# Flamingo block on 8 cores: batch 1's products for maxima all in pass 0, batch 0's packed ahead of it, the expert weights loaded in pass 1

## The chip, the cores and the metric

One Trainium2 chip, 8 cores, one program on all of them; each core works on 4 of the 32 batches (100 queries, 1,444 context rows each) and holds its own copy of the weights. No core talks to another. The metric is the device time of the slowest core, in microseconds (us); the median of three runs of the kernel before is 528.18 us.

## The reference, cut to what matters

Two layers, each a cross-attention and a feed-forward part, with residuals gated by a tanh:

```python
x = x + tanh(g_xattn[0]) * xattn0(layernorm(x), ctx)      # 16 heads of 8, softmax over 1444 keys
x = x + tanh(g_ffn[0])   * gated_experts(layernorm(x))    # 16 experts mix q, k, v; causal attention of 100x100
x = x + tanh(g_xattn[1]) * xattn1(layernorm(x), ctx)
x = x + tanh(g_ffn[1])   * moe_swiglu(x)                  # 8 experts, top 2, and a shared one
```

What the change touches is the attention: scores of each head against 1,444 keys, the exact maximum of each row of scores, `exp(score - max)`, and the product with the values.

## The kernel before, in words

The attention of a layer and batch is a *pass*; there are 8 (`PASSES`), four batches in layer 0 and the same four in layer 1. A pass works through 48 *units* (`UNITS`, the s of the code): in each, `score` (line 1043) multiplies packed bf16 parts of the keys (`Kp`) and the queries (`Qp`), ScalarE takes the exponential (line 637), and `weigh_values` (line 1057) multiplies by the values `V`. The row maxima are subtracted inside `score`, as three extra rows of `Qp` that meet rows of ones in `Kp`; so before pass j can begin, `Qp` needs the parts of the queries (line 453), `Kp` those of the keys (line 457), and the negated maxima (line 482). All three go out to DRAM and come back, all on one DMA queue that SyncE fills in program order: `write_queries` (line 473, waits for `q_split`), `write_keys` (line 463, waits for `k_split`), `pack` (lines 453 and 457, wait for `q_out` and `k_out`), and `shift_rows` (lines 480 and 482, the first waits for `m_split`, the second for the first to have landed).

The maxima come from a second product at fp32r, `Qm` by `k_r` (line 963): 13 tiles of 128 rows, three products a tile, 39 in all (`MAXES`). Of each three, ScalarE takes a rectified difference (line 617), VectorE a maximum (line 723) and a fused add and maximum (line 727). When all 39 are read, VectorE reduces them to `mmax` (line 731), TensorE transposes that (kind "T", line 967), and VectorE makes the three bf16 parts `mT` (lines 741 to 745, `m_split`).

Steps run from -2 to 8. Step j is pass j together with the preparation of later ones: `prep(step)` is the batch two ahead and `coming(step)` the one next. For prep the kinds are K (key projection, three thirds), X and Q (query projection) and N (the first 12 products for maxima, `EARLY`); for coming V (values), M (the other 27 products) and T. Steps -2 and -1 have no pass of their own: they are the start. Each kind has a place s in the step (`OTHERS`, `_slot_users`), `place` changes it for some steps, and `users_of` sorts them. TensorE, ScalarE and VectorE all go through that one list in order; the results pass through four PSUM slots in rotation, and a product must wait until the slot's last user has been read. In TensorE's program the scores of unit s come ahead of the list's entries for s.

The keys take one more way. ScalarE puts them into `k32` (line 572), VectorE rounds them to `k_r` (lines 707 and 710) and to bf16 (line 711), GpSimd makes the two lower bf16 parts (lines 512, 514 and 517, nine operations a batch), which `k_split` announces. `high_keys` of the next batch waits on VectorE for `k_out`, that is, for the keys written by line 463 to have landed; it stands at s = 6 of a step (22 in step -1, from `SECOND_LATER`). GpSimd also spreads the queries into `Qm` (line 525) as soon as VectorE has them (line 754); for batches 0 and 1 that comes ahead of the splits.

The program has two blocks here. In the first, SyncE issues the loads (lines 402 to 416) and clears `qscr` in DRAM (line 416); the other engines begin the second when SyncE has issued the last of them. `write_queries(0)` waits for that clear to land. The expert weights (`f0_w`, line 412) are first read in step 2.

## Time and profile before

| | |
|---|---|
| runs | 526.59, 528.18, 529.08 us, median 528.18 |
| profiled execution | 524.56 us, of which the span of the slowest core is 522.7 us; the cores' spans lie between 516.6 and 522.7 us |
| busy on core 0 | TensorE 440.1 us, VectorE 348.6, ScalarE 303.3, GpSimd 151.5 |
| first scores of pass 0 | 59.06 us on core 0 |
| last mT ahead of pass 0 | 53.27 us on core 0 |

Times in the rows count from the first instruction of the core. In a timeline row the columns are start, duration, engine, line, operation, what is written and read, count, and in brackets how long the engine was idle before it and what ended that. SPq rows are issues of DMAs: their duration is that of the issue, not of the transfer.

### The profile page before, as it was taken

What the parts mean: (1) busy time and instruction counts of PE and PEld (TensorE: products, weight loads), DVE (VectorE), ACT (ScalarE), POOL (GpSimd) and SP (SyncE); (2) the same over time, 40 slices, a digit from 0 to 9 for tenths busy, and PEclk for the clock granted to TensorE, in tenths of its full rate; (3) what the DMA queues carried; (4) which work ended last, traced back from release to release, by engine and by line L of the source; (5) the groups of instructions that cost most, each with busy time, mean ns of one, the idle gap of its engine ahead of it and who ended that gap; (6) DMA issues with size and microseconds to landing.
All of it is one profiled execution on the core that took longest, in us unless ns stands there. A gap on an engine that the chain in (4) does not pass through costs nothing. (4 is left out here: it accounts for less than half of the span.)

```text
span 522.7 us, 13785 instructions; the slowest of 8 cores (516.6 to 522.7 us)
## 1 busy us (share of the span) xinstructions
PE 440.1 (84%) x5222; PEld 326.1 (62%) x5222; DVE 348.6 (67%) x980; ACT 303.3 (58%) x692; POOL 151.5 (29%) x127
## 2 busy tenths in 40 slices
PE   1594879898799979989798979998989787699996
PEld 0262457666576757777676757676666454577774
DVE  3898586776955897388738794678755203695663
ACT  0352576775666676468546766578768486363331
POOL 1635380161502522161306150432000040144510
PEclk9997598997999998999799989999989879599999
DMA  8959674275049103930175006900771940000000
GB/s 182 235 125 159 122 129 64 71 133 87 2 115 163 13 3 102 144 46 3 64 130 96 3 3 153 135 4 3 169 120 57 320 129 1 1 1 2 0 0 18
DMA packets 19008, 43.15 MB, mean 83 GB/s; under 512 B 4823, under 2 KB 5879, under 8 KB 18815
## 3 DMA queue, kind: packets, MB, share of 16 engines
q1 hardware_dynamic: 18943, 42.27, 39.6%
q8 instruction: 43, 0.70, 0.7%
q14 instruction: 22, 0.18, 0.2%
HBM read 32.04 MB, written 10.08 MB: 81 GB/s over the span
## 5 line engine op out<-in xcount | busy, mean ns | idle before, releaser
L637 ACT ACTIVATE probs<-scores 128x400 f32<-128x400 f32 (+1 forms) x384 | 177.4, 506 | 83.0 <-PE scores L1043 81.9
L963 PE MATMUL slot<-k_r,Qm 128*128 128x480 f32 (+1 forms) x312 | 142.4, 494 | 10.5 <-DVE k_r L707 4.7
L1043 PE MATMUL scores<-Qp,Kp 99*128 99x200 bf16 (+1 forms) x768 | 125.7, 263 | 8.3 <-ACT probs L637 6.1
L723 DVE TENSOR_REDUCE mx<-slot 128x1 f32<-128x484 f32 x104 | 68.4, 658 | 65.2 <-PE slot L963 64.8
L1043 PEld LDWEIGHTS scores<-Qp,Kp 99*128 99x128 bf16 (+1 forms) x768 | 61.3, 106 | 55.4 <-issue 24.8
L1057 PE MATMUL o_ps<-probs,V 128*9 128x100 f32 (+1 forms) x3072 | 90.2, 261 | 1.1 <-issue 1.1
L1057 PEld LDWEIGHTS o_ps<-probs,V 128*9 128x9 f32 (+1 forms) x3072 | 65.2, 94 | 20.5 <-issue 9.6
L963 PEld LDWEIGHTS slot<-k_r,Qm 128*128 128x128 f32 x312 | 63.0, 209 | 22.6 <-issue 8.6
L617 ACT ACTIVATE over<-slot 128x480 f32<-128x480 f32 x104 | 59.9, 576 | 21.8 <-PE slot L963 21.6
L727 DVE CUSTOM_DVE_ANT_0 over<-slot,over 128x480 f32<-128x480 f32 x104 | 67.8, 652 | 3.3 <-PE slot L963 2.9
L512 POOL TENSOR_TENSOR key_space<-key_space 128x480 f32<-128x480 f32 (+1 forms) x24 | 27.0, 1127 | 118.4 <-DVE key_space L711 118.4
L525 POOL TENSOR_TENSOR Qm<-q,columns 128x1600 fp32r<-128x1600 f32 x8 | 23.0, 2872 | 110.5 <-DVE q L754 110.5
L952 PE MATMUL slot<-ctx,wkv 96*128 96x480 f32 (+1 forms) x48 | 25.8, 625 | 11.0 <-PEq L399 11.0
L957 PE MATMUL slot<-wkv,ctx 96*128 96x128 f32 (+1 forms) x192 | 31.3, 288 | 4.0 <-DVE mx L723 4.0
L1207 ACT ACTIVATE silu<-clip 128x400 f32<-128x400 f32 x33 | 17.7, 536 | 25.9 <-DVE clip L1254 25.8
L957 PEld LDWEIGHTS slot<-wkv,ctx 96*128 96x128 f32 (+1 forms) x192 | 28.6, 196 | 6.5 <-DVE mx L723 4.6
L579 ACT ACTIVATE V<-slot 128x256 f32<-128x256 f32 (+1 forms) x48 | 18.8, 392 | 19.7 <-PE slot L957 19.7
L517 POOL TENSOR_TENSOR key_space<-key_space 128x480 bf16<-128x480 f32 (+1 forms) x24 | 28.6, 1192 | 1.9
L514 POOL TENSOR_TENSOR key_space<-key_space 128x480 bf16<-128x480 f32 (+1 forms) x24 | 27.0, 1125 | 0.0
L1172 PE MATMUL y_ps<-hT,key_space 128*128 128x400 f32 x64 | 27.0, 508 | 0.0
L1267 DVE TENSOR_TENSOR hT<-silu,up_ps 128x400 f32<-128x400 f32 x29 | 16.5, 570 | 10.6 <-PE up_ps L1088 9.2
L572 ACT ACTIVATE key_space<-slot,columns 128x480 f32<-128x480 f32 (+1 forms) x24 | 15.8, 662 | 10.9 <-PE slot L952 10.8
(227 smaller groups left out, 616.0 us busy)
## 6 DMA issues: line engine op xcount, KB each, us to landing
kscr<-key_space SPq DMA_DIRECT2D x8, 1083.0 KB, 6.9
Kp<-kscr SPq DMA_DIRECT2D x8, 1083.0 KB
Kp<-kscr SPq DMA_DIRECT2D x8, 722.0 KB
expert_space<-in_f_wgu SPq DMA_DIRECT2D x1, 4096.0 KB, 17.8
Kp<-kscr SPq DMA_DIRECT2D x8, 361.0 KB
ctx<-in_ctxT SPq DMA_DIRECT2D x4, 541.5 KB, 18.3
expert_space<-in_f_w SPq DMA_DIRECT2D x1, 2048.0 KB, 21.7
Qp<-qscr SPq DMA_DIRECT2D x8, 150.0 KB
```

The source lines that it names most:

```text
L512: nc.gpsimd.tensor_tensor(kr[:, third], k32[:, third], ks[:, 0, third], ALU.subtract).then_inc(k_res, 1)
L514: nc.gpsimd.tensor_tensor(ks[:, 1, third], k32[:, third], ks[:, 0, third], ALU.subtract).then_inc(k_res, 1)
L517: nc.gpsimd.tensor_tensor(ks[:, 2, third], kr[:, third], ks[:, 1, third], ALU.subtract).then_inc(k_split, 1)
L617: done = nc.scalar.activation(over[:, (MT * j + tile) % 2, :], src[:, 0:NPAIR], ACT.Relu)
L637: nc.scalar.activation(probs[0:w, n % NP_], scores[0:w, n % NE, 0:QW], ACT.Exp).then_inc(exped, 1)
L723: now_read(nc.vector.tensor_reduce(mx[:, 0, i:i + 1], src[:, 0:CUT[1]], AX.X, ALU.max), step, kind, n)
L727: now_read(nc.vector.tensor_tensor_reduce(more, src[:, 0:NPAIR], more, 1.0, -3.0e38, ALU.add, ALU.max, mx[:, 1, i:i + 1]), step, kind, n)
L957: last = nc.tensor.matmul(slot[0:KW[t], c:c + D], ctx_sb[:, j % B, KS[t]:KS[t] + KW[t]], wv_sb[:, j // B, :], start=True, stop=True)
L963: last = nc.tensor.matmul(slot[:, 0:CUT[part + 1] - CUT[part]], rounded(Qm[:, j % 2, cols(i // NTH, P)]), rounded(k_r[:, j % 2, CUT[part]: ...
L1043: last = nc.tensor.matmul(scores[0:KW[n], unit % NE, cols(a, 2 * NQ)], Kp[0:ROWS + SH, nb, g, KS[n]:KS[n] + KW[n]], Qp[0:ROWS + SH, nb, co ...
L1057: last = nc.tensor.matmul(o_ps[32 * a:32 * a + HD + 1, cols(q, NQ)], V[0:KW[n], j % 2, n, 4 * q + a, :], probs[0:KW[n], unit % NP_, cols(a ...
L1172: nc.tensor.matmul(y_ps[:, 0:TOK], sdn if e == E else wdn[:, e, c, :], hT[:, k % NB, :], start=(k == 0), stop=(k == NC - 1)).then_inc(down ...
```

## The change

`early_of(j)` gives the number of early products: none for batch 1, 12 for every other. So step -1 has no N, and pass 0 has all 39 M of batch 1 at s = 0 to 33 in place of 27. In step -1 the places of M and T are halved: M at 0 to 16 in place of 0 to 33, T at 19 in place of 38, so that T stands ahead of batch 1's K. The layer norm for batch 1's queries begins at s = 20 in place of 16. SyncE clears `qscr` right after the load of the ones, ahead of the context of batches 1 and 2; the context of batch 3 is loaded in step 0 between `pack(1)` and `shift_rows(1)`, and the expert weights in step 1 between `pack(2)` and `shift_rows(2)`; TensorE's wait for them moves from step 0 to step 2.

```diff
-SECOND_LATER, SOONER = 16, 38
+SECOND_LATER, SECOND_LNQ, SOONER = 16, 20, 38
+def early_of(j):
+    return 0 if j == 1 else EARLY
-def _slot_users():
-    late = MAXES - EARLY
-    users = [(M_START + n * (M_END - M_START) // (late - 1), "M", EARLY + n) for n in range(late)]
+def _slot_users(early=EARLY):
+    late = MAXES - early
+    users = [(M_START + n * (M_END - M_START) // (late - 1), "M", early + n) for n in range(late)]
-USERS = _slot_users()
+USERS, USERS_ALL = _slot_users(), _slot_users(early_of(1))
 def place(step, kind, i, at):
+    if step == STEPS[1] and kind in "MT":
+        return at // 2
 def users_of(step):
-    users = [(k, i, place(step, k, i, at)) for k, i, at in USERS if INDEX[k](step) is not None]
+    users = [(k, i, place(step, k, i, at)) for k, i, at in (USERS_ALL if coming(step) == 1 else USERS)
+             if INDEX[k](step) is not None and (k != "N" or i < early_of(prep(step)))]
 def product_of(j, n):
-    return (j - 2, "N", n) if n < EARLY else (j - 1, "M", n)
+    return (j - 2, "N", n) if n < early_of(j) else (j - 1, "M", n)
...
-                sp.dma_start(ctx_sb[:, 1, :], ap["ctxT"][cols(1, DC), :]).then_inc(ctx_in[1], 16)
-                sp.dma_start(env["f0_w"], ap["f0_w"]).then_inc(experts_in, 16)
-                for b in range(2, B):
-                    sp.dma_start(ctx_sb[:, b, :], ap["ctxT"][cols(b, DC), :]).then_inc(ctx_in[b], 16)
                 sp.wait_ge(init, 2)
                 sp.dma_start(qscr.rearrange("b t r c -> (b t r) c"), Qp[0:ROWS, 0, 0:MROWS]).then_inc(q_clear, 16)
+                for b in range(1, B - 1):
+                    sp.dma_start(ctx_sb[:, b, :], ap["ctxT"][cols(b, DC), :]).then_inc(ctx_in[b], 16)
...
                     if coming(step) is not None:
                         pack(coming(step))
+                    if step == 0:
+                        sp.dma_start(ctx_sb[:, B - 1, :], ap["ctxT"][cols(B - 1, DC), :]).then_inc(ctx_in[B - 1], 16)
+                    if step == 1:
+                        sp.dma_start(env["f0_w"], ap["f0_w"]).then_inc(experts_in, 16)
+                    if coming(step) is not None:
                         shift_rows(coming(step))
...
-                    if n == PLAIN and step > STEPS[0]:
-                        dve.wait_ge(m_ready, prep(step))
+                    if n == PLAIN and j >= 1:
+                        dve.wait_ge(m_ready, j)
...
-                        if s == LNQ_AT and prep(step) is not None and step > STEPS[0]:
+                        if s == (SECOND_LNQ if step == STEPS[1] else LNQ_AT) and prep(step) is not None and step > STEPS[0]:
...
+                    if expert_batch(step) == 0:
+                        pe.wait_ge(experts_in, 16)
                     if step == 0:
-                        pe.wait_ge(experts_in, 16)
                         pe.wait_ge(ones_in, 16)
```

## Rows read from the trace of the kernel before

**Rows 1.** The page, part 1: busy time of each engine, core 0.
```profile
PE 440.1 (84%) x5222; PEld 326.1 (62%) x5222; DVE 348.6 (67%) x980; ACT 303.3 (58%) x692; POOL 151.5 (29%) x127
```

**Rows 2.** Windows, core 0: stretch, length, busy time by engine, clock, DMA share, GB/s.
```profile
44.00:57.00 13.00, 6.12 (x14) 3.71 (x14) 12.09 (x25) 2.23 (x5) 11.95 (x10) 0.57 0.86 130
...
59.06:102.30 43.24, 38.06 (x529) 27.20 (x529) 31.81 (x77) 31.39 (x71) 13.44 (x10) 0.92 0.52 97
102.30:150.90 48.60, 43.02 (x591) 31.25 (x579) 37.90 (x112) 33.61 (x79) 17.24 (x14) 0.89 0.46 88
```

**Rows 3.** Timeline of TensorE, core 0: transpose of the maxima, first scores of pass 0.
```profile
50.90 0.37 PE L967 MATMUL slot<-ident,mmax 128*13 128x128 f32 x1 [5.86 <-DVE mmax L731]
...
59.06 0.49 PE L1043 MATMUL scores<-Qp,Kp 99*128 99x200 bf16 x2 [1.82 <-DMA Qp<-mscr]
...
59.80 0.56 PE L1043 MATMUL scores<-Qp,Kp 99*128 99x200 bf16 x2
```

**Rows 4.** Timeline of SyncE's DMA issues, core 0, from 30 to 99 us.
```profile
30.05 1.34 SPq L473 DMA_DIRECT2D qscr<-qs  x2
31.43 0.60 SPq L463 DMA_DIRECT2D kscr<-key_space  x1
...
38.74 1.93 SPq L457 DMA_DIRECT2D Kp<-kscr  x3
53.30 0.32 SPq L480 DMA_DIRECT2D mscr<-mT  x1
57.35 0.24 SPq L482 DMA_DIRECT2D Qp<-mscr  x1
...
96.71 0.32 SPq L480 DMA_DIRECT2D mscr<-mT  x1
98.05 0.24 SPq L482 DMA_DIRECT2D Qp<-mscr  x1
```

**Rows 5.** Timeline, core 0: batch 0's and 1's keys through GpSimd, SyncE, VectorE.
```profile
29.32 1.10 POOL L517 TENSOR_TENSOR key_space<-key_space 128x480 bf16<-128x480 f32 x1
...
44.82 2.88 POOL L525 TENSOR_TENSOR Qm<-q,columns 128x1600 fp32r<-128x1600 f32 x1 [14.40 <-DVE q L754]
...
56.50 1.10 POOL L517 TENSOR_TENSOR key_space<-key_space 128x480 bf16<-128x480 f32 x1
...
58.95 0.61 SPq L463 DMA_DIRECT2D kscr<-key_space  x1
...
66.44 0.41 DVE L710 CAST k_r<-key_space 128x484 fp32r<-128x484 f32 x1 [2.40 <-DMA kscr<-key_space]
```

**Rows 6.** Timelines of cores 2 (first two rows) and 6: keys back, maxima written.
```profile
65.02 0.41 DVE L710 CAST k_r<-key_space 128x484 fp32r<-128x484 f32 x1 [4.11 <-DMA kscr<-key_space]
...
95.92 0.32 SPq L480 DMA_DIRECT2D mscr<-mT  x1
...
68.76 0.41 DVE L710 CAST k_r<-key_space 128x484 fp32r<-128x484 f32 x1 [3.98 <-DMA kscr<-key_space]
...
99.82 0.32 SPq L480 DMA_DIRECT2D mscr<-mT  x1
```

**Rows 7.** Timeline, core 0: end of the first block, start of the second.
```profile
7.80 2.60 SPq L416 DMA_DIRECT2D qscr<-Qp  x1
...
11.00 3.55 PE L952 MATMUL slot<-ctx,wkv 96*128 96x484 f32 x4 [11.00 <-PEq L399]
```

**Rows 8.** Timeline of VectorE, core 0: two tiles of maxima that follow each other.
```profile
30.33 0.66 DVE L723 TENSOR_REDUCE mx<-slot 128x1 f32<-128x484 f32 x1
...
31.48 0.66 DVE L723 TENSOR_REDUCE mx<-slot 128x1 f32<-128x484 f32 x1
```

**Rows 9.** Windows inside pass 0, core 0, columns as in rows 2.
```profile
76.00:80.00 4.00, 1.09 (x27) 0.97 (x31) 3.83 (x11) 1.40 (x4) 1.96 (x2) 1.00 1.04 176
84.00:92.00 8.00, 8.00 (x138) 5.90 (x138) 4.88 (x10) 6.72 (x18) 1.71 (x1) 1.00 0.01 3
```

**Rows 10.** DMA issues by line: count, KB each, median us to landing.
```profile
expert_space<-in_f_w SPq DMA_DIRECT2D x1, 2048.0 KB, 21.7
```

## Prediction

> **What bounds the kernel now.** I read the page first. TensorE is busy 84% of the span [rows 1], so in the passes the sum of its work is the first suspect, and what an edit of the start can save is the time up to pass 0. So I looked at the stretches next. Pass 0 (59.06 to 102.30) has TensorE at 38.06 of 43.24 us and VectorE at 31.81; pass 1, with more work, has 43.02 of 48.60 [rows 2]. From step 1 on the two kernels do the same work in the same order, but for one load. So the question is by how much the start of pass 1, now at 102.3 us, moves.
>
> Then the timeline up to pass 0. The first scores start when `Qp<-mscr` has landed [rows 3]. The maxima look guilty: the transpose waits 5.86 us for `mmax` [rows 3]. But on SyncE's queue `mscr` is issued at 53.30 and its successor only at 57.35, 4.05 us later, where the same pair one pass on takes 1.34 us (96.71 to 98.05) [rows 4]. In between the queue is full: the stretch 44 to 57 has a DMA share of 0.86 [rows 2], and that is `Kp`, issued at 38.74 [rows 4]. So the maxima wait behind the keys, which need some 18.4 us from issue (38.74 to about 57.15, just before 57.35). The keys bound the start of pass 0, and the maxima come second.
>
> Third, what bounds pass 0 early on. At s = 6 VectorE waits until the written keys of batch 1 have landed: 66.44 us on core 0 after 2.40 us idle [rows 5], 65.02 on core 2 and 68.76 on core 6 [rows 6]. From there to the issue of batch 1's maxima it is 30.3 us on core 0 (96.71, rows 4), 30.9 on core 2 and 31.1 on core 6 [rows 6]. The length is the same whatever the start; pass 0 counts from this moment, and a lead at 59 us is lost in this wait.
>
> **The change, part by part.**
>
> *The start of the second block.* TensorE starts at 11.00, behind the last DMA issue of the first block, which ends at 7.80 + 2.60 = 10.40 [rows 7]. The change takes the issues of the expert weights and of one context out of it, some 1.6 us. The loads that the first products wait for stand ahead of these in both kernels. So all up to pass 0 moves 1.6 us ahead (bounds: 0 if those loads land late, 1.6).
>
> *The clear of qscr.* `write_queries(0)` issues at 30.05, and the keys follow at 31.43, though GpSimd has them at 29.32 + 1.10 = 30.42 [rows 4, 5]. With the clear ahead of the contexts that gate goes: 1.0 us on core 0, nothing on cores whose clear lands earlier. So `kscr` is issued at 31.43 - 1.0 - 1.6 = 28.8, lands 7.3 us later (31.43 to 38.74) at 36.1, `Kp` lands 18.4 later at 54.6, and the first scores run at 54.6 + (59.06 - 57.15 = 1.9) = 56.5, which is 2.6 us earlier on core 0 and 1.6 on most others.
>
> *Batch 0's maxima, packed.* VectorE takes a tile every 1.15 us (30.33 to 31.48) when nothing stands between [rows 8]. Nine tiles are left after the early ones: about 27.6 + 9 x 1.15 + 1.0 (the small operations between) = 39.0, and `mT` 1.6 us later, 40.6 in place of 53.27. That is 12.7 us earlier, but SyncE issues `mscr` after `Kp` (36.1 to 38.1), and it queues behind it: it lands with it at 54.7. What it gains is nothing, as the keys hide it. The Trainium skill, DMA: Bandwidth & Descriptors, section Queues, rings and completion order, says that each engine takes descriptors in ring order; by this rule, with which the 4.05 us against 1.34 agree, the early maxima cannot overtake the keys.
>
> *Batch 1's keys, later.* K, X and Q of batch 1 stand behind T now. T runs at 39.4. From there VectorE has the layer norm (2.6 us), three key splits (2.5), and the queries, in step with TensorE and ScalarE: `q` at about 46.1 in place of 44.5 (bounds 45.1 to 47.3; before it came 7.9 us after the first K with maxima between, and without these it takes 6.7 by my count). GpSimd then needs 2.88 us for `Qm` and nine splits: 44.82 to 57.60 is 12.8 us [rows 5]. So `k_split` of batch 1 comes at 58.9 to 59.4, just when SyncE issued it before (58.95, where it had stood behind `Qp<-mscr` and the queries). It lands at 66.7 in place of 66.4. The wait at s = 6 therefore ends 0.3 us later (bounds -0.7 and +1.5), and the 2.6 us of lead turn into idle time of VectorE.
>
> *Twelve products into pass 0.* They were done between 51 and 58 us, while all waited for `Kp`, so taking them out saves nothing. In pass 0 they are four tiles. On VectorE one is two operations and a read of the accumulator, 0.66 + 0.65 + 0.08 = 1.39 us, or 1.15 in sequence [rows 8]; on TensorE a product is under 0.37 us at the full clock (score and product together take 0.74, 59.06 to 59.80, at half of it [rows 2, 3]), by estimate 0.30. The stretch after the wait is VectorE's: at 76 to 80 it is busy 3.83 of 4 us and TensorE 1.09. From 84 on it is TensorE's, 8.00 of 8 [rows 9]. From s = 6 to 20 VectorE has 12 of these operations in place of 8, 4 x 0.7 = 2.8 us. From s = 21 on there are four products more for TensorE and three operations more for VectorE: between 4 x 0.30 = 1.2 and 3 x 0.7 = 2.1, I take 1.5, for TensorE is the fuller one. Sum 4.3. The lower bound is 1.2 (VectorE's part falls into its idle time), the upper 5.6 and the 0.4 of scores that now come later, 6.0.
>
> *The moved loads.* The context of batch 3 (0.54 MB) goes out behind `Kp` of batch 1, over by about 90 us, and is read in step 1. The expert weights took 21.7 us among other loads [rows 10]; the queue is in use 0.46 of the 48.6 us of pass 1, so 26 us are free [rows 2], and the maxima of that pass come late in it, about 42 us in. I cost both at nothing; if that cover were gone, each microsecond by which the weights outlast it would delay `mscr`, and the pass after it.
>
> *Sum for core 0:* 0.3 + 4.3 = +4.6 us at the start of pass 1, and nothing after that gives it back. 524.56 + 4.6 = 529.2 in a profiled execution; the median of the runs before stands 3.6 above that execution, so 528.18 + 4.6 = 532.8 us.
>
> **The clock.** TensorE is idle from about 45.6 to 56.5, and will start pass 0 at the half clock. In the rows it had been idle 5.86 us, and the granted clock of 44 to 57 was 0.57 [rows 2, 3]. On core 0 it also started at the half clock before, so this is no new term there. TensorE: Matmul & The Clock Gate of the Trainium skill, Part 1, says that the gate opens by recent activity, which speaks against this change, since the twelve products were that activity. At half clock TensorE needs some 10 us for the units up to s = 8, until 66.3, and VectorE frees the slot at 66.7 + 0.75 + 0.66 = 68.1: hidden by 1.8 us.
>
> **The rivals.**
> - *Absorbed* (22%). The added products fall into time in which TensorE or VectorE idle anyway (5.2 and 11.4 us in pass 0, rows 2). For it: the idle time is there. Against: each is idle where the other is full [rows 9]. +0.3 and +1.2: 529.7 us.
> - *Faster* (10%). The lead at the start of pass 0 survives. It does if batch 1's keys are back with the pass: the wait at s = 6 has to end 2.6 us earlier than now, at 63.8, so `q` has to be there by 43.2. Then -2.6 and at best the absorbed 1.2 give -1.4; with a shorter wait than before on top (2.40 us idle now, rows 5), down to -3.5: 524.7 to 526.8, say 525.2 us. Against: T stands ahead of batch 1's keys, and nine tiles take 10.4 us.
> - *Two waits add up* (13%). The half clock lasts beyond the cover and the denser products meet the slots held by the waiting VectorE, so TensorE stalls and drops its clock again: 1.5 for a later arrival, 2 for the second drop on top of +4.6: 536.3 us.
> - *Forecast* (55%): 532.8, by itself 530.5 to 535.5.
>
> **How the numbers follow.** The range takes in most of the absorbed case and the double wait: 528.3 (just above no change) to 537.0. About 0.5% (2.6 us) is what a measurement can tell from no change. Faster than 525.5: 0.10. Within: the absorbed case, and 2 points of the forecast's low end, 0.24. Slower: 0.66.
>
> **What would show it.** In the profile after: second block at 9.4; `mscr` issued near 40.7 with 14 us until `Qp<-mscr`; first scores near 56.5; TensorE idle for some 10 us ahead of them; line 710 in pass 0 near 66.7 after 5 us or more idle; `mscr` of batch 1 near 101; pass 1 from 106.9. Wrong if `mscr` lands while `Kp` is on its way, if line 710 runs before 65, or if from there to batch 1's `mscr` it is still 30 to 31 us.

## The result, and the profile after

The change makes the kernel a little slower: 530.2 us (median of 20 runs, 527.71 to 536.11) against 527.24 us for the kernel before, run beside it 20 times (528.18 was the median of its three first runs), a ratio of 1.0048 [1.0032, 1.0063]. That is +2.5 us by the ratio, where +4.6 was forecast, and lies on the bound of 0.5% between no change and slower. The ratio leaves out executions in which the cores of one die ran at a lower clock than the others, two of the twenty after, which is why it gives 2.5 us where the medians differ by 3.0. The profiled execution took 529.57 us; the cores' spans lie between 518.2 and 527.8 us.

Much of what follows uses means over the eight cores, each read from the same row of each core's timeline, because the cores differ more from each other now than before. Each mean is of one profiled execution. Kernels of this document whose programs are the same up to pass 1 differ by up to 1.2 us in the return of batch 1's keys, and by up to 0.5 us in the time from there to pass 1, so smaller differences say nothing. Pass 1 counts from its first exponential. All in us:

| | before | after | after - before |
|---|---|---|---|
| second block begins | 11.3 | 10.3 | -0.9 |
| first scores of pass 0 | 58.8 | 56.6 | -2.2 |
| `q` of batch 1 ready (line 765 after) | 44.4 | 46.3 | +1.8 |
| `kscr` of batch 1 issued | 58.7 | 59.4 | +0.8 |
| batch 1's keys back (line 710, after: 721) | 67.0 | 65.6 | -1.4 |
| from there to the first exponential of pass 1 | 36.4 | 38.6 | +2.3 |
| first exponential of pass 1 | 103.4 | 104.2 | +0.9 |
| pass 1 | 47.9 | 50.1 | +2.2 |
| first exponential of pass 2 | 151.3 | 154.3 | +3.0 |

So the loss is there at the start of pass 2, and it has two parts: 2.3 us in pass 0 after the keys are back, and 2.2 us in pass 1, where the forecast had none. A gain of 1.4 us ahead of both takes a part back. Up to the start of pass 6 the difference stays at 2.8 to 3.2 us. Pass 6 then takes 37.5 us in place of 36.2 in these two executions, with the same program; in the twelve other kernels it takes 36.6 to 38.2, so this is not put down to the change.

The page after, part 1 and the group of the products with the values, both of core 3, the slowest. In a group: busy time, mean ns of one, and behind the second bar the idle time ahead of them.

```profile
PE 437.2 (83%) x5222; PEld 323.1 (61%) x5222; DVE 346.9 (66%) x980; ACT 303.7 (58%) x692; POOL 151.2 (29%) x127
...
L1068 PE MATMUL o_ps<-probs,V 128*9 128x100 f32 (+1 forms) x3072 | 90.2, 261 | 6.3 <-issue 6.3
```

The work is what it was [rows 1]. The 6.3 us ahead of line 1068 are new: before, the page of core 0 has 1.1 us for the same products (line 1057). "issue" says that the engine waited for nothing that the profile gives as its releaser.

*The start.* SyncE's last issue of the first block, core 0 (first row) and core 6 (second row):

```profile
4.94 5.96 SPq L422 DMA_DIRECT2D ctx<-in_ctxT  x2
...
5.31 1.23 SPq L422 DMA_DIRECT2D ctx<-in_ctxT  x2
```

The same two loads take 5.96 us to issue on one core and 1.23 on the other. So the second block begins at 9.0 to 9.4 us on cores 1, 2, 5 and 6 (9.4 was forecast) and at 11.3 to 11.5 on the four others, as late as before [rows 7]: the cost of the long issue moved from the clear (2.60 us, rows 7) to the contexts.

*SyncE on core 0*, which answers to rows 4:

```profile
30.97 0.41 SPq L469 DMA_DIRECT2D kscr<-key_space  x1
...
36.82 1.91 SPq L463 DMA_DIRECT2D Kp<-kscr  x3
42.75 0.33 SPq L486 DMA_DIRECT2D mscr<-mT  x1
55.83 0.24 SPq L488 DMA_DIRECT2D Qp<-mscr  x1
...
60.81 0.40 SPq L469 DMA_DIRECT2D kscr<-key_space  x1
...
98.56 0.33 SPq L486 DMA_DIRECT2D mscr<-mT  x1
99.90 0.23 SPq L488 DMA_DIRECT2D Qp<-mscr  x1
...
108.18 1.91 SPq L463 DMA_DIRECT2D Kp<-kscr  x3
110.13 0.71 SPq L508 DMA_DIRECT2D expert_space<-in_f_w  x1
```

The maxima of batch 0 go out at 42.75 in place of 53.30, and then it takes 13.08 us until they can be read back, where it took 4.05: they lie behind `Kp`, as the forecast had it. `kscr` of batch 0 leaves 0.46 us ahead of before on this core and lands in 5.85 us in place of 7.31. While it was on its way before, 441 DMA packets under 512 bytes moved too, against 29 after; the queries, written in such small pieces, were issued right ahead of it before (30.05, rows 4) and are through by then now.

*The first scores and the keys' return*, core 0, TensorE and VectorE:

```profile
57.71 0.49 PE L1054 MATMUL scores<-Qp,Kp 99*128 99x200 bf16 x2 [10.13 <-DMA Qp<-mscr]
```

```profile
67.01 0.41 DVE L721 CAST k_r<-key_space 128x484 fp32r<-128x484 f32 x1 [4.04 <-DMA kscr<-key_space]
```

The idle time of TensorE that the forecast gave as some 10 us is there. VectorE waits 4.04 us at line 721, 2.40 before [rows 5]. On this core, which got no lead from the first block, the keys are back 0.6 us later than before; on core 1 they are back at 63.81, where it was 66.02.

*Pass 0 after that wait*, windows of core 0 (columns as in rows 2), first the kernel before, then after:

```profile
66.44:96.71 30.27, 25.10 (x388) 18.21 (x376) 25.37 (x63) 20.62 (x49) 13.44 (x10) 0.94 0.50 81
...
80.00:84.00 4.00, 4.00 (x37) 3.08 (x28) 3.12 (x15) 1.77 (x5) 0.00 (x0) 0.57 0.87 122
...
95.30:97.10 1.80, 1.80 (x40) 1.29 (x40) 1.47 (x5) 0.97 (x2) 0.00 (x0) 1.00 0.00 0
```

```profile
67.01:98.56 31.55, 26.34 (x365) 18.13 (x369) 28.23 (x73) 21.94 (x51) 13.19 (x10) 0.99 0.59 95
...
76.00:80.00 4.00, 3.30 (x48) 2.11 (x48) 3.86 (x12) 2.13 (x6) 2.63 (x3) 1.00 1.03 175
80.00:84.00 4.00, 3.58 (x51) 2.78 (x51) 3.71 (x16) 2.45 (x7) 0.00 (x0) 1.00 1.08 148
...
97.20:99.00 1.80, 1.80 (x29) 1.25 (x31) 1.52 (x5) 0.96 (x2) 0.00 (x0) 0.62 0.00 0
```

The first row of each starts where the keys are back and ends where the maxima are issued: 30.27 and 31.55 us. Before, TensorE is idle for most of 76 to 80 (1.09 us busy, rows 9) and then runs at half clock (0.57). After, the added products fill that stretch (3.30 busy), and the half clock is gone (1.00). It comes back once, at 97.2 (0.62), where before it was 1.00.

*Pass 1, core 0*: the windows of the pass, and TensorE, then ScalarE, at the place of the new idle time.

```profile
105.84:155.78 49.94, 42.11 (x584) 30.80 (x580) 38.08 (x112) 33.46 (x78) 17.23 (x14) 0.90 0.56 118
```

```profile
118.39 0.43 PE L1068 MATMUL o_ps<-probs,V 128*9 128x100 f32 x9
123.23 1.19 PE L1068 MATMUL o_ps<-probs,V 128*9 128x100 f32 x23 [4.41 <-issue]
```

```profile
124.90 0.50 ACT L648 ACTIVATE probs<-scores 128x400 f32<-128x400 f32 x1 [5.61 <-PE scores L1054]
```

A unit's 32 products are cut after the ninth, TensorE stands for 4.41 us, and ScalarE waits 5.61 for it. Pass 1 has 0.56 of the DMA engines' time in place of 0.46 [rows 2]. The stop is at this same place on every core, behind the same number of matmuls and weight loads (1,585): 3.8 to 5.4 us on all eight after; before 3.8 and 2.9 on two cores, 1.1 and 1.0 on two, none on four. A second, smaller stop stands 248 such instructions further on, 0.7 to 0.9 us on three cores after and 1.2 us on one before. The longest stop of pass 1 has a mean of 4.5 us against 1.1, and this difference of 3.4 is more than what pass 1 lost.

### The profile page after: what moved, and what is told of

Same layout as the page of the kernel before. It is cut to its first block and busy times, and to the rows that moved or that the text cites. A ratio compares the mean times of both kernels' runs of the same rounds, so it can differ in the third digit from the quotient of the medians.

```text
span 527.8 us, 13786 instructions; the slowest of 8 cores (518.2 to 527.8 us)
## 1 busy us (share of the span) xinstructions
PE 437.2 (83%) x5222; PEld 323.1 (61%) x5222; DVE 346.9 (66%) x980; ACT 303.7 (58%) x692; POOL 151.2 (29%) x127
## 5 line engine op out<-in xcount | busy, mean ns | idle before, releaser
L974 PE MATMUL slot<-k_r,Qm 128*128 128x480 f32 (+1 forms) x312 | 138.6, 480 | 13.0 <-DVE k_r L718 4.7
L1054 PEld LDWEIGHTS scores<-Qp,Kp 99*128 99x128 bf16 (+1 forms) x768 | 61.3, 106 | 63.8 <-issue 34.0
L974 PEld LDWEIGHTS slot<-k_r,Qm 128*128 128x128 f32 x312 | 60.6, 204 | 24.4 <-issue 8.9
L963 PE MATMUL slot<-ctx,wkv 96*128 96x480 f32 (+1 forms) x48 | 25.9, 627 | 11.3 <-PEq L407 11.3
L968 PE MATMUL slot<-wkv,ctx 96*128 96x128 f32 (+1 forms) x192 | 30.0, 282 | 0.1
## 6 DMA issues: line engine op xcount, KB each, us to landing
ctx<-in_ctxT SPq DMA_DIRECT2D x4, 541.5 KB, 11.2
```

Source lines behind the costliest of these rows:

```text
L968: last = nc.tensor.matmul(slot[0:KW[t], c:c + D], ctx_sb[:, j % B, KS[t]:KS[t] + KW[t]], wv_sb[:, j // B, :], start=True, stop=True)
L974: last = nc.tensor.matmul(slot[:, 0:CUT[part + 1] - CUT[part]], rounded(Qm[:, j % 2, cols(i // NTH, P)]), rounded(k_r[:, j % 2, CUT[part]: ...
L1054: last = nc.tensor.matmul(scores[0:KW[n], unit % NE, cols(a, 2 * NQ)], Kp[0:ROWS + SH, nb, g, KS[n]:KS[n] + KW[n]], Qp[0:ROWS + SH, nb, co ...
```

## The experiments

Two things had to be explained: why pass 1 is longer, and what the products really cost in pass 0. Theory A for pass 1 was that the expert weights in that pass cause the stop; theory B that it is the place of the transfers in the pass. The means over the eight cores, of all kernels that the argument rests on:

| | keys back | pass 1 begins | `Kp` of batch 2 issued, after that | longest stop in pass 1 | pass 1 | pass 2 begins |
|---|---|---|---|---|---|---|
| before | 67.0 | 103.4 | 5.3 | 1.1 | 47.9 | 151.3 |
| after | 65.6 | 104.2 | 3.1 | 4.5 | 50.1 | 154.3 |
| after, weights at the start | 66.1 | 104.6 | 4.8 | 1.8 | 48.6 | 153.2 |
| before, weights in pass 1 | 64.5 | 101.3 | 4.1 | 3.0 | 49.9 | 151.2 |
| loads alone | 64.4 | 101.3 | 5.5 | 0 | 47.7 | 149.0 |
| order alone | 68.4 | 107.4 | 4.6 | 2.0 | 48.7 | 156.1 |
| after, 12 products back | 65.7 | 101.9 | 4.9 | 2.1 | 49.6 | 151.5 |
| after, keys held | 65.4 | 104.0 | 7.2 | 0 | 48.0 | 152.0 |

### The weights, put back and moved by themselves

After, with the weights back in the first block (between the contexts' issues and the end of the block):

```diff
+                sp.dma_start(env["f0_w"], ap["f0_w"]).then_inc(experts_in, 16)
...
-                    if step == 1:
-                        sp.dma_start(env["f0_w"], ap["f0_w"]).then_inc(experts_in, 16)
```

> The changed kernel, but the expert weights are loaded again in the first block, behind the contexts of batches 1 and 2, so nothing but the packed keys and the maxima goes over the queue in pass 1. Theory A (the weights in pass 1 lengthen it: the gap of TensorE inside line 1068 there, 3.8 to 5.4 us, is what they cost): the gap falls to the 0 to 3.8 us of the kernel before, pass 1 from 50.0 to 48.0 us, and the time from 530.2 to about 528.5 (the second block starts 0.6 later). Theory B (the gap comes with the moment at which the keys of batch 2 are issued within the pass, 1.7 to 4.3 us after its start in place of 4.0 to 6.2): pass 1 stays at 50 us and the time at 530 to 531.

529.12 us, 1.0033 [1.0011, 1.0054]. The stop did not go everywhere: three cores still have 4.3 to 5.4 us of it, with no weights in pass 1. These three issued `Kp` of batch 2 3.3 to 4.3 us into the pass; a fourth core issued it at 3.9 and has no stop.

Before, with the weights moved to step 1 and TensorE's wait with them:

```diff
-                sp.dma_start(env["f0_w"], ap["f0_w"]).then_inc(experts_in, 16)
...
+                    if step == 1:
+                        sp.dma_start(env["f0_w"], ap["f0_w"]).then_inc(experts_in, 16)
+                    if coming(step) is not None:
                         shift_rows(coming(step))
...
-                    if step == 0:
+                    if expert_batch(step) == 0:
```

> The kernel before, with one edit: the expert weights are loaded in step 1 between the packed keys of batch 2 and the maxima, and TensorE waits for them in step 2. Theory A: pass 1 grows from 48.0 to 50 us, and the second block starts 0.6 us earlier: +1.4 us on the time before. Theory B: pass 1 stays at 48.0 and the time is the same or up to 0.6 lower.

527.31 us, 0.9991 [0.9962, 1.002]. Pass 1 begins 2.1 us earlier and takes 2.0 longer, with a stop of 2.9 to 4.4 us on six cores. So the move of the weights can go with the stop, but the run can't tell whether it is the weights or their neighbour `Kp`, which goes out at 4.1 in place of 5.3 us into the pass.

### All loads alone, all of the order alone

Before, with every change to the loads and none to the order of the work:

```diff
                 sp.dma_start(qscr.rearrange("b t r c -> (b t r) c"), Qp[0:ROWS, 0, 0:MROWS]).then_inc(q_clear, 16)
+                for b in range(1, B - 1):
+                    sp.dma_start(ctx_sb[:, b, :], ap["ctxT"][cols(b, DC), :]).then_inc(ctx_in[b], 16)
...
+                    if step == 0:
+                        sp.dma_start(ctx_sb[:, B - 1, :], ap["ctxT"][cols(B - 1, DC), :]).then_inc(ctx_in[B - 1], 16)
+                    if step == 1:
+                        sp.dma_start(env["f0_w"], ap["f0_w"]).then_inc(experts_in, 16)
```

> The kernel before with all that the change does to the loads (clear of qscr first, batch 3's context in step 0, weights in step 1) and nothing of what it does to the order of the products. The second block should start up to 1.6 us earlier, batch 1's keys be back for VectorE 1.4 to 2.5 us earlier than before (65.6 or less on the mean of the cores, 67.0 before), and pass 0 from there as long as before, 36.4 us. Start of pass 1 at 101 to 102 (103.4 before). With theory A pass 1 takes 50 us and the whole is even with before (-0.5 to +0.5); with theory B it takes 48 and the whole is 1.5 to 2.5 us faster than before.

525.93 us, 0.9975 [0.9952, 0.9998]. Core 7, the slowest: SyncE's issues in pass 1, TensorE's first scores of that pass, and from its page the products with the values.

```profile
106.06 1.88 SPq L455 DMA_DIRECT2D Kp<-kscr  x3
107.99 0.93 SPq L500 DMA_DIRECT2D expert_space<-in_f_w  x1
```

```profile
100.44 0.34 PE L1046 MATMUL scores<-Qp,Kp 99*128 99x200 bf16 x2
```

```profile
L1060 PE MATMUL o_ps<-probs,V 128*9 128x100 f32 (+1 forms) x3072 | 89.0, 259 | 0.0
```

The weights go out 7.6 us behind the first scores of the pass (107.99 - 100.44) and no core stops: 0 us on all eight. So weights in the pass do not by themselves make the stop, and theory A falls as it was put. They are not free where `Kp` goes out early: of the 41 cores with weights behind a `Kp` issued less than 4.9 us into the pass, 22 have the second stop, 0.5 to 3.3 us; of 13 such cores without weights, one. And the loads by themselves are a gain of 0.25%: the keys of batch 1 are back 2.6 us earlier, and pass 1 starts 2.1 earlier.

The other half, after with all loads where they were:

```diff
+                sp.dma_start(ctx_sb[:, 1, :], ap["ctxT"][cols(1, DC), :]).then_inc(ctx_in[1], 16)
+                sp.dma_start(env["f0_w"], ap["f0_w"]).then_inc(experts_in, 16)
+                for b in range(2, B):
+                    sp.dma_start(ctx_sb[:, b, :], ap["ctxT"][cols(b, DC), :]).then_inc(ctx_in[b], 16)
...
-                for b in range(1, B - 1):
-                    sp.dma_start(ctx_sb[:, b, :], ap["ctxT"][cols(b, DC), :]).then_inc(ctx_in[b], 16)
```

> The changed kernel with all its loads put back as before; left is the order: 12 products of batch 1 in pass 0, batch 0's maxima packed. The clear of qscr gates the keys of batch 0 again and the second block starts at 11. From the return of batch 1's keys to the start of pass 1 it should take 38.6 us, as in the changed kernel (36.4 before), since the 12 products are in pass 0. With theory A pass 1 has 48 us and the time is +2.5 to +3.5 on before; with theory B pass 1 has 50 us and the time is +4 to +5.

531.04 us, 1.0086 [1.0057, 1.0115]. The two halves, -0.25% and +0.86%, make +0.61%, which is the whole (0.48%) within its interval. The order is what costs: keys back 1.4 us later, 39.0 us from there to pass 1 in place of 36.4. The stop is about 4 us on the four cores whose `Kp` goes out 2.6 to 4.4 us into pass 1, and 0 on the four where it goes out at 5.4 or later, without any weights in the pass.

### The twelve products back

After, with `early_of` always giving 12, so that batch 1 has its early products in step -1 again and pass 0 has 27:

```diff
-    return 0 if j == 1 else EARLY
+    return EARLY
```

> The changed kernel, but batch 1 has its 12 early products again, in step -1 behind its queries, and 27 in pass 0. Theory (they cost nothing ahead of pass 0, and 2.2 us in it): first scores and the return of batch 1's keys as in the changed kernel (56.6 and 65.6 on the mean of the cores), from there to pass 1 36.4 us in place of 38.6; start of pass 1 near 102.0, time 528 (530.2 in the changed kernel). If the twelve products delayed pass 0 when they stand ahead of it, first scores would come later than 57.

527.24 us, 0.9972 [0.9948, 0.9997]. From the keys' return to pass 1 it is 36.3 us, as before (36.4), in place of 38.6: the twelve products cost 2.4 us there, not 4.3 (2.1 to 2.6, if the kernels with the same order up to pass 1 are all taken: 36.3 and 36.7 against 38.6 to 38.9). Pass 1 begins at 101.9; 102.0 was expected. The keys' return did not move (65.7 and 65.6), and pass 1 is still 49.6 us, with a stop on five of the eight cores.

### The keys held until the tenth unit

If the stop comes from where `Kp` lies in the pass, holding this one transfer has to end it, with the weights still behind it. After, with a wait ahead of the loads into `Kp` in `pack`:

```diff
+                    if j == 2:
+                        sp.wait_ge(scored, UNITS + 9)
```

> The changed kernel, with one wait added on SyncE: the packed keys of batch 2 are not issued before the ninth unit of pass 1 is scored, some 7.5 us into the pass (1.7 to 4.3 us now); the weights stay behind them. Theory B (TensorE waits for its next instructions, and what delays them is the transfer of the packed keys when it starts ahead of that fetch): the gap inside line 1068 in pass 1 goes from 3.8 to 5.4 us on every core to nothing, pass 1 from 50.1 to 47.8 us, time about 528. Rival C (the gap has its place in the program and nothing to do with that transfer): gap and pass 1 as they are, 530.2. Rival D (the keys held back miss something else, such as their own pass): pass 2 starts late.

529.36 us, 1.0015 [0.9993, 1.0037]. Core 0: SyncE, TensorE's first scores of pass 1, and the unit that was cut, with its neighbour. Below them the group on the page, of core 5.

```profile
110.87 1.91 SPq L465 DMA_DIRECT2D Kp<-kscr  x3
112.83 0.73 SPq L510 DMA_DIRECT2D expert_space<-in_f_w  x1
```

```profile
103.26 0.34 PE L1056 MATMUL scores<-Qp,Kp 99*128 99x200 bf16 x2
...
113.01 0.88 PE L1070 MATMUL o_ps<-probs,V 128*9 128x100 f32 x32
115.82 0.87 PE L1070 MATMUL o_ps<-probs,V 128*9 128x100 f32 x32
```

```profile
L1070 PE MATMUL o_ps<-probs,V 128*9 128x100 f32 (+1 forms) x3072 | 90.3, 262 | 0.0
```

The stop is 0 on all eight cores, pass 1 takes 48.0 us in place of 50.1, and pass 2 begins 2.3 us earlier. The weights even go out later in the pass than in the kernel after. What the kernel after loses in pass 1 is this stop, and the place of `Kp` decides over it. The whole kernel, at 1.0015, lies below the 1.0048 of the kernel after, but the two intervals still touch.

Held for two units less:

```diff
+                    if j == 2:
+                        sp.wait_ge(scored, UNITS + 7)
```

> The changed kernel with the packed keys of batch 2 held to the seventh unit of pass 1 only, 4.2 us into the pass in place of 7.2. Theory B (what counts is whether the transfer begins ahead of the fetch of TensorE's next instructions): in the profiles so far a start up to 4.4 us into the pass went with a gap of 2.9 to 5.4 us on 33 of 35 cores or so, and one from 4.8 on with none on most; so the gap should be there on most cores, 3 to 4.5 us, pass 1 49.5 us. Rival (any wait on SyncE there makes the gap go, for instance because it changes the order of the issues): no gap, pass 1 of 48.

528.9 us, 1.0033 [1.0008, 1.0057]. I had expected a stop on most cores. The hold bound only on three, where `Kp` went out at 4.4 us (stops of 0, 3.3 and 3.8 us); on the other five it went out by itself at 4.9 to 6.5, and there is no stop. So this run says little beside the others.

Over the 14 kernels with eight cores each it reads: `Kp` issued 0.7 to 4.6 us into pass 1, a longest stop of 2.9 to 5.4 us on 37 of 44 cores and none on 7; between 4.7 and 4.9 us, 1.1 to 2.3 us on 5 of 10; later, none on 58 of 58.

*What ends the stop.* The traces of these runs hold the DMA packets too, and among them those that bring instructions. Their queue q8 moves 43 packets of 16 KB. Below is this queue while `Kp` is on its way (queue, kind: packets, MB, share of the 16 DMA engines). The first two lines are core 0 of the kernel after from 108.18, the issue of `Kp`, to 120.30: they have no q8 packet. The third is the same core from 120.30 to 122.00. The last is core 0 of the kernel with the hold, from 108.20 to 110.80, ahead of its `Kp` at 110.87.

```profile
q1 hardware_dynamic: 616, 1.71, 92.3%
q14 instruction: 1, 0.01, 0.2%
...
q8 instruction: 1, 0.02, 5.1%
```

```profile
q8 instruction: 1, 0.02, 3.9%
```

It is the sixth q8 packet in both. After, it runs from 120.31 to 121.69, and TensorE goes on at 123.23; with the hold it starts at 108.28 and nothing stops. The 112 cores agree. On the 40 with a stop at the first place, this packet lands 12.0 to 16.4 us into the pass, and TensorE goes on 1.3 to 1.8 us behind it. On the 72 others it has landed by 11.2 us. On the seven cores with an early `Kp` and no stop, it started 0.2 to 2.6 us behind the issue of `Kp`; on the 40 that stop, 5.8 to 12.4 us behind it. And all 186 stops of over 0.5 us under "issue" that TensorE has in these runs, from 1 us into pass 0 on, end 1.2 to 2.1 us behind the landing of a q8 packet. So TensorE waits for its next instructions, and `Kp`, issued ahead of the packet that brings them, makes that packet late.

### Batch 1's splits ahead of its Qm

Pass 0 was forecast to count from the return of batch 1's keys. After, with the splits first on GpSimd for batch 1:

```diff
-                        if prep(step) <= 1:
+                        if prep(step) == 0:
```

> The changed kernel, but GpSimd splits batch 1's keys ahead of spreading its queries. The keys are then split near 54 us, and SyncE issues them as soon as it is through with batch 0's maxima, near 56.5 (59.4 now). Theory (pass 0 counts from the return of batch 1's keys): that return comes 2.9 us earlier, at 62.7, and pass 1 starts up to 2.9 us earlier, at 101.3 to 102.5 with what the later Qm costs. Rival (the start of pass 0 and the sum of its work decide, not this wait): pass 1 starts as now, 104.2, or later, since Qm comes later.

528.38 us, 0.9986 [0.9958, 1.0013]. `kscr` of batch 1 went out 2.7 us earlier, at 56.7, but line 721 ran only 0.95 us earlier, at 64.6; 2.9 was expected. Core 0 of this kernel:

```profile
63.77 0.41 DVE L721 CAST k_r<-key_space 128x484 fp32r<-128x484 f32 x1 [2.39 <-ACT key_space L583]
```

On this and four more cores the wait ends with ScalarE, which brings batch 2's keys out of PSUM (line 583), and not with the DMA. Those keys come from TensorE in pass 0 and so follow its start. Two waits end at nearly the same time at this line, and taking away one shows the other.

### The maxima ahead of the keys

Is it the queue behind which batch 0's maxima lie, and does pass 0's start matter? After, with the maxima sent out and read back ahead of `Kp` for batch 0:

```diff
+                    if j == 0:
+                        shift_rows(j)
...
-                    if coming(step) is not None:
+                    if coming(step) is not None and coming(step) > 0:
                         shift_rows(coming(step))
```

> The changed kernel, but SyncE sends batch 0's maxima (there at 41 us) ahead of its packed keys, which could go at 36. The keys then go out at about 42.7 and land 18.4 us later, so the first scores run at about 61 (56.6 now): the maxima cannot be what bounds the start, the keys are. Theory (the lead at the start of pass 0 is lost in the wait at s = 6): batch 1's keys, issued at 59.4 behind them, are back at 67 (65.6), and pass 1 starts 1.5 to 2.5 us later than now though pass 0 starts 4.4 later. Rival (the start of pass 0 decides): pass 1 starts 4.4 us later, time 534.5.

533.25 us, 1.0091 [1.0064, 1.0117]. SyncE and VectorE, core 0:

```profile
39.91 0.33 SPq L488 DMA_DIRECT2D mscr<-mT  x1
41.25 0.23 SPq L490 DMA_DIRECT2D Qp<-mscr  x1
41.53 1.92 SPq L465 DMA_DIRECT2D Kp<-kscr  x3
```

```profile
66.75 0.41 DVE L723 CAST k_r<-key_space 128x484 fp32r<-128x484 f32 x1 [1.95 <-ACT key_space L585]
```

With an empty queue the maxima take 1.34 us in place of 13.08, so it is the queue. `Kp` waits for them, and the first scores come 5.1 us later (61.6): the keys bound the start. Pass 1 begins only 2.6 us later (106.8), because from the wait at s = 6 on it is 38.3 us as in the kernel after (38.6), and that wait moved by 2.9. Here it ends with ScalarE's keys on seven cores.

### Versions that beat both kernels

The loads alone were a gain, the order a loss, and the hold ends the stop. Loads alone with the hold for j = 2:

```diff
+                    if j == 2:
+                        sp.wait_ge(scored, UNITS + 9)
```

> The kernel before with the loads of the change, none of its order of products, and the packed keys of batch 2 held until the ninth unit of pass 1. It had no gap in pass 1 in the last profile of the loads alone, where those keys went out 4.8 to 6.3 us into the pass; held to 7.2 it can have none. Theory: keys of batch 1 back at 64.4, pass 1 from 101.3, pass 2 from 149.0, time 524.5 to 526.5 us, 1 to 3 less than before.

524.28 us, 0.9938 [0.9919, 0.9956]. There was no stop to take away here in pass 1. Pass 2 begins 0.7 us ahead of the loads alone, but 0.6 of it was there at the start of pass 1, where the two programs do not differ yet. So the 1.6 us between the two medians are not shown to come from the hold. The same hold on the kernel with its twelve products back:

> The changed kernel with both of its costs taken out: the 12 early products of batch 1 back in step -1, and the packed keys of batch 2 held to the ninth unit. Theory: 36.3 us from the return of batch 1's keys (65.7) to pass 1 (102.0), no gap, pass 1 of 47.9 us, pass 2 from 149.9; time 525 to 527, 3 to 5 less than the changed kernel, and about one more than the loads alone with the same hold, since batch 1's keys come back 1.2 us later.

525.18 us, 0.9952 [0.9933, 0.9971]: the stop (2.1 us in the mean) is gone, pass 1 takes 46.6 us in place of 49.6.

In the kernel with loads alone and the hold, a stop of the same kind stands in pass 6, and TensorE has idle time in pass 7, where the feed-forward's weights (4 MB in one of the loads) come in. So the last was a hold there too:

```diff
-                    if j == 2:
-                        sp.wait_ge(scored, UNITS + 9)
+                    if j in (2, PASSES - 1):
+                        sp.wait_ge(scored, UNITS * (j - 1) + 9)
```

> As the run with the loads alone and the keys of batch 2 held, and the packed keys of the last batch held to the ninth unit of pass 6 as well, where the traces show a second such gap (1.2 to 4.5 us at about 385 or 392 us). Theory B: that gap goes, pass 6 is 1.5 to 3 us shorter, time 523 to 525. Rival: the gap in pass 6 has another cause and stays, time as without.

520.69 us (519.81 to 521.27), 0.9872 [0.9848, 0.9895]: 6.8 us less than the kernel before, the best of all. But its page, core 4, has

```profile
L1062 PE MATMUL o_ps<-probs,V 128*9 128x100 f32 (+1 forms) x3072 | 90.1, 260 | 5.4 <-issue 5.4
```

so the stop in pass 6 did not go; it moved from some 17 us into the pass, behind a value projection, to some 25 us, into line 1062, where the packet of instructions behind the old one is due, and is 2.1 to 3.6 us there on all cores (1.4 to 2.9 at its old place). The idle time in pass 7, 1.3 to 4.2 us on six cores, is left on two (1.4 and 1.8). It is mostly of another kind: on five of the six it ends with ScalarE's exponential, and ScalarE had waited up to 4.4 us for those weights (line 663, from `in_f_wgu`); with the second hold it waits at most 2.0. In the means pass 6 is 1.0 us longer and pass 7 0.8 shorter, which does not add up to the 3.6 us between the medians; in the two profiled executions the cores' spans have means of 515.5 and 516.5 us. Why the second hold helps as much as it does is left open.

## Why the prediction was right in sign and wrong in size

Two steps failed. The twelve products were costed at 4.3 us by summing instruction times, and they cost 2.3: the cost in pass 0 was mis-sized by about two. And "nothing after that gives it back" put everything behind pass 0 at nothing, where pass 1 lost 2.2 us to a late load of TensorE's instructions. They went against each other, and the total came out at little over half of the forecast. The forecast's times were worked out for core 0, so they are held against core 0 first.

*The start of the second block* (-1.6): right on four cores, nothing on the four others, where the two contexts took 5.96 us to issue. The forecast's lower bound, 0, named another reason.

*Clear, keys and the first scores*: 57.71 us on core 0, where 56.5 was forecast: a lead of 1.35 us in place of 2.6. `kscr` of batch 0 left at 30.97 and not at 28.8, as this core got no lead from the first block, and landed in 5.85 us, where the forecast had kept 7.3. That the mean of the cores, 56.6, equals the forecast is luck. The path was right: `Kp` bounds this point, which the run with the maxima ahead of the keys shows.

*Batch 0's maxima hidden by the keys*: right. They go out at 42.75 on core 0 (40.7 forecast; 41.4 in the mean), 13 us before they can be read (14 forecast). The Trainium skill, DMA: Bandwidth & Descriptors, section Queues, rings and completion order, has the engines take descriptors in ring order; the pair 13.08 us behind `Kp` and 1.34 ahead of it agrees.

*Batch 1's keys 0.3 us later*: they are back 0.6 later on core 0 and 1.4 earlier in the mean. On core 0 the near hit is luck, as two terms missed: the queries come at 47.62 (46.1 forecast, at most 47.3) and `kscr` goes out at 60.81 (58.9 to 59.4 forecast), but it lands in 6.2 us, where I took 7.3 from batch 0 of the kernel before. In the mean it takes 6.1 us, and 8.3 before. `kscr` now goes out 4.6 us behind `Qp<-mscr`, and before it was 1.6. In the other kernels in which `Kp` goes ahead of the maxima the two numbers go together: 1.6 to 2.5 us behind, it lands in 6.7 to 8.3; 4.2 to 4.7 behind, in 6.1 to 6.9. That the traffic ahead of it is the reason fits this and is not tested by itself.

*Twelve products in pass 0, 4.3 us*: this term was mis-sized. It measures 2.3 us after against before, and 2.4 by taking them back. The sum of instruction times was made as if each engine's full stretch had no slack that the products themselves could remove. The windows from the keys' return to 3 us ahead of the maxima's issue show what it left out, as means of the eight cores: VectorE's idle time falls from 4.3 to 2.7 us, and the time lost to the half clock (one minus the granted clock, times the length) from 3.2 to 0.2 us; TensorE's busy time rises by 1.4 us only, where the nine or ten products that came into this stretch are about 2.9 at the forecast's 0.30. Before, TensorE ran dry behind VectorE and then worked at half clock; the added products keep it going. Of the 2.3 us, 1.3 arise in this stretch. The other 1.0 arises in the last 10 us of the pass, where five cores now run a stretch at 1.2 GHz (0.62 on core 0 from 97.2) and lose 1.7 us of clock each; on the three others this part is as long as before. From the maxima's issue to pass 1 it takes 6.3 to 7.1 us in the seven kernels with 39 products in pass 0, and 6.1 in the seven with 27. TensorE: Matmul & The Clock Gate of the Trainium skill, Part 1, has the clock follow how busy the engine was lately. The forecast used this rule against the change, for the start of the pass, where it cost nothing; it decided inside the pass, and for the change. That the products remove the half clock is read from all eight cores of this pair, and the kernel with the twelve taken back has 2.3 us of it again.

On core 0 itself the sum for pass 0 measures 1.3 us up to the maxima's issue and 1.5 behind it, 2.8 in place of 4.3, and pass 1 starts 3.4 us later in place of 4.6.

*Nothing after pass 0*: this step failed outright. "Nothing after that gives it back" looked for gains only, and the moved loads were costed by bytes and free time of the queue, which both held: the weights landed in 22.4 to 26.5 us, well ahead of the maxima. What was missed is a stop of TensorE that the kernel before has already on four cores (1.1 us on the page of core 0, under "issue"), and which becomes 3.8 to 5.4 us on all eight as `Kp` of batch 2 goes out 3.1 us into the pass in place of 5.3. The chain on SyncE did not get longer: `mscr` of batch 1 leaves at 97.1 (97.2 before), `kscr` of batch 2 at 100.5 (101.0), and `Kp` at 107.3 (108.6). But pass 1 starts 0.9 us later, since behind the maxima's issue it now takes 7.1 us to the first exponential in place of 6.1, by the half clock there. These are the 2.2 us between 5.3 and 3.1. The hold gives 2.1 us of pass 1 back.

*Sum.* Forecast +0.3 and +4.3; measured -1.4, +2.3 and +2.2, together +3.0 at pass 2. So the +2.5 of the ratio is right in its sign, and little over half the size; two terms came out too high and one, put at nothing, too low. On core 0 the terms are +0.6, +2.8 and +1.3, together +4.7 at pass 2. That this is nearly the forecast's 4.6 is luck again. The forecast's 532.8 us also stood on 528.18 for the kernel before, 0.9 above the median of twenty runs.

*The rivals.* Absorbed gave 529.7 us, nearest to what came, and its mechanism holds for about half of the products' cost; but its other part, +0.3 for the keys, was not there, and what fills its place is the stop. Faster named its condition rightly: with the keys back at 64.4 (63.8 was asked for), the loads alone gave 525.9 us (525.2 forecast for that case), though that kernel leaves out the new order. Two waits add up did not occur; the second drop of the clock came, but some 30 us behind the place that it had there. Of the signs given for a miss, one came on four cores: line 721 ran before 65 us. The other, 30 to 31 us from there to the maxima's issue, did not come by the letter, but the 31.5 us are 1.3 above before, much nearer to no cost than to the forecast.

*The cause of the stop.* That it hangs on the issue of `Kp` is shown by the hold, and that it ends when a packet of instructions has come is read from the traces of all 14 kernels. The forecast could have seen it: on core 0 of the kernel before the sixth packet lands at 114.87, and the stop of 1.09 us ends at 116.54. Open is why `Kp` holds that packet back for 5.8 us or more on most cores and not on seven. That both pass through the same DMA engines would fit, but no run here separates the two, and the trace does not show when the packet was asked for.

## What to carry to other kernels

Work that is moved into a pass can cost less than the sum of its instructions, as here, where it fed an engine that ran dry and paid for that with its clock: look at the granted clock of the stretches behind each idle time before you add. And an idle time under "issue" that only some cores show is a warning: here it hung on when a large transfer started, and a change that shifted the pass against its transfers spread it to all cores. Look at what the instruction queues move just ahead of its end. Try the parts of a change apart; here the loads were a gain of 0.25% and the order a loss of 0.86%, and the loads with two holds of a transfer gave 1.3%.

## What the hardware did that I had not expected

- TensorE stops for 2.9 to 5.4 us in the middle of a unit on 37 of 44 cores where a 2.2 MB transfer was issued less than 4.7 us into the pass; issued from 5.0 us on, on none of 58.
- Those stops end 1.2 to 2.1 us behind the landing of a 16 KB packet of instructions.
- Issuing the same two DMAs took 5.96 us on one core and 1.23 us on another in one execution.
- A small transfer takes 1.34 us on an idle queue and 13.08 behind `Kp`.
